# Expert tiles in pairs: blocks of 256 slots of one expert in layers 1 and 2, and the second bias added by VectorE

### Which function is being tuned?

```python
# layer 1 (cut); layer 2 has relu instead of gelu and a softmax over the two best logits
probs = softmax(xf @ gate_w + gate_b)
top2_vals, top2_idx = top_k(probs, 2)
cw = zeros((N, E)).at[arange(N)[:, None], top2_idx].add(top2_vals)
for e in range(8):
    h = gelu(xf @ W1[e] + b1[e])        # 256 -> 512
    y = h @ W2[e] + b2[e]               # 512 -> 256
    out = out + cw[:, e][:, None] * y
# x = x + ffn(layernorm(x)), layer 0 has 32 experts of width 64 and uses one for each node
```

### What was edited?

In layers 1 and 2 an expert's slots are rounded up to 256 instead of 128, which makes 58 tiles, in 29 pairs of one expert. The new class `PairedExperts` takes the place of `Experts` there; layer 0 keeps the old one. The hidden layer of both tiles of a pair is made by products with 256 columns instead of 128. The two bias products of each result are gone; all 8 bias rows lie on all 128 partitions in the place of the selector, and VectorE adds the high half and the bias row, then the low half. The activation buffer `hact` is a single one of 128 x 1024.

```diff
@@ -33,7 +33,8 @@
 def expert_tiles(E, A):
-    n = (A * N + E * (P - 1)) // P
+    w = P if A == 1 else 2 * P
+    n = (A * N + E * (w - 1)) // w * (w // P)
     return n + n % 2
@@ -110,6 +111,7 @@
         al_bc = BIG[:, YG:YG + 512].rearrange("p (i d) -> p i d", i=2)
         gv = BIG[:, YG + 512:YG + 512 + 5 * KT * HEADS].rearrange("p (i n) -> p i n", i=5)
         selE = BIG[:, 16384:16384 + E0 * P // 2].bitcast(F16)
+        b2rows = BIG[:, 16384:16384 + E1 * D]
         rowsf = XX[0:1, 0:NROWS]
         b2f = XX[:, NROWS:NROWS + 4 * D]
         itmp = XX[:, NROWS + 4 * D:NROWS + 4 * D + 512].bitcast(I32)
@@ -154,7 +156,6 @@
         idxs = sb("idxs", [P, JMAX], U32)
         eid = sb("eid", [1, JMAX], I32)
         rt2 = sb("rt2", [1, JMAX + 2, 1])
-        packed = sb("packed", [1, JMAX, 1])
         degs = sb("degs", [P, KT])
         dinv = sb("dinv", [P, KT])
         dtmp = sb("dtmp", [P, 2, KT])
@@ -185,6 +186,7 @@
         rt = R2[:, 7 * LG:7 * LG + 4 * E0].rearrange("p (i e) -> p i e", i=4)
         rti = R2[:, 7 * LG + 4 * E0:7 * LG + 6 * E0].bitcast(I32).rearrange("p (i e) -> p i e", i=2)
         lg = [R2[:, i * LG:(i + 1) * LG] for i in range(8)]
+        packed = R2[0:1, 4 * LG + 640:4 * LG + 640 + JMAX].rearrange("p (j o) -> p j o", o=1)
         diag = XX[:, 0:14 * P].rearrange("p (q c) -> p q c", c=P)
         cwh = X1[:, 0:NP // 2].bitcast(F16)
         cwl = X1[:, NP // 2:NP].bitcast(F16)
@@ -1407,7 +1409,11 @@
                 for s, v in self.prod.freed:
                     sp.wait_ge(s, v)
                 F[self.i].sp(sp)
-                sp.dma_start(selE, io["selE"]).then_inc(self.st["sel"], 16)
+                if self.A == 1:
+                    sp.dma_start(selE, io["selE"]).then_inc(self.st["sel"], 16)
+                else:
+                    b2 = io["b2"][0:self.E, self.i * D:(self.i + 1) * D].rearrange("(o e) d -> o e d", o=1)
+                    sp.dma_start(b2rows.rearrange("p (e d) -> p e d", d=D), b2.to_broadcast([P, self.E, D])).then_inc(self.st["sel"], 16)
                 after(sp, self.prod)
                 W[self.i + 1].sp(sp)
@@ -1531,10 +1537,12 @@
                 link(op)
                 upto = scan(T, S, S2, KT, lambda z, i, j: z[:, i:j, :])
-                link(v.tensor_scalar(rti[:, 0:1, 0:E], upto[:, KT - 1:KT, :], float(P - 1), None, ALU.add))
-                link(v.tensor_scalar(rti[:, 1, 0:E], rti[:, 0, 0:E], 7, None, ALU.logical_shift_right))
+                link(v.tensor_scalar(rti[:, 0:1, 0:E], upto[:, KT - 1:KT, :], float(A * P - 1), None, ALU.add))
+                link(v.tensor_scalar(rti[:, 1, 0:E], rti[:, 0, 0:E], 6 + A, None, ALU.logical_shift_right))
                 tiles = rt[:, 0, 0:E]
                 link(v.tensor_copy(tiles, rti[:, 1, 0:E]))
+                if A == 2:
+                    link(v.tensor_scalar(tiles, tiles, 2.0, None, ALU.mult))
                 ends = scan(tiles, rt[:, 1, 0:E], rt[:, 2, 0:E], E, lambda z, i, j: z[:, i:j])
                 first = rt[:, 3, 0:E]
                 link(v.tensor_tensor(first, ends, tiles, ALU.subtract))
@@ -1639,6 +1647,13 @@
                 v.tensor_copy(many[:, :], many_f[0:1, 2:3]).then_inc(s["ok"], 1)
+        def with_bias(v, s, e, out, both, done):
+            k = dv.inc(v.tensor_tensor(out, both[:, 0:D], b2rows[:, dyn(e * D, D)], ALU.add))
+            v.wait_ge(dv.sem, k)
+            v.tensor_tensor(out, out, both[:, D:2 * D], ALU.add).then_inc(s[done], 1)
         class Experts:
@@ -1816,6 +1831,171 @@
                     if j + 2 < J:
                         low(j + 2)
                     result(j)
+        class PairedExperts:
+            def __init__(self, i, E, hid, b1, func, route):
+                self.i, self.J, self.E, self.HT = i, TILES[E], E, hid // E // P
+                self.Q = self.J // 2
+                J, Q = self.J, self.Q
+                self.st = Stage("seq", **{f"g{u}": 16 * len(range(u, J, 4)) for u in range(4)}, t3=J, xf=J, hm=Q, ha=Q, hi=Q, lo=Q,
+                                ym=J, yo=J, **{f"sc{u}": 16 * len(range(u, J, 4)) for u in range(4)})
+                self.hid, self.b1, self.b2, self.func, self.route = hid, b1, i, func, route
+                self.done = [self.st.end(f"sc{u}") for u in range(4)]
+                self.wh, self.wl = fsplit(4 * hid)
+            xg = X2[:, 0:1024].bitcast(F16).rearrange("p (u n) -> p u n", u=4)
+            xf = X2[:, 1024:2048].bitcast(F16).rearrange("p (u a i n) -> p u a i n", u=2, a=2, i=4)
+            hact = X2[:, 2048:3072].rearrange("p (t n) -> p t n", t=4)
+            hh = X2[:, 3072:4096].bitcast(F16).rearrange("p (u t n) -> p u t n", u=2, t=4)
+            hl = X2[:, 4096:5120].bitcast(F16).rearrange("p (u t n) -> p u t n", u=2, t=4)
+            yo = XX[:, 0:1024].rearrange("p (u n) -> p u n", u=4)
+            def experts(self, eng, q):
+                v = eng.value_load(eid[0:1, 2 * q:2 * q + 1], min_val=0, max_val=self.E ** 3 - 1)
+                return v % self.E, v // self.E ** 2
+            def pool(self, pool):
+                s = self.st
+                for z, n in self.route.indexed:
+                    pool.wait_ge(z, n)
+                after(pool, self.route.prod)
+                def gather(j):
+                    if j >= 4:
+                        s.wait(pool, "t3", j - 3)
+                    pool.indirect_dma_start(self.xg[:, j % 4, :], None, xrows[:, :],
+                                            bass.IndirectOffsetOnAxis(ap=idxg[:, j:j + 1], axis=0)).then_inc(s[f"g{j % 4}"], 16)
+                for j in range(4):
+                    gather(j)
+                W[self.i + 1].pool(pool)
+                after(pool, self.route)
+                for j in range(4, 8):
+                    gather(j)
+                for j in range(self.J):
+                    if j + 8 < self.J:
+                        gather(j + 8)
+                    s.wait(pool, "yo", j + 1)
+                    pool.indirect_dma_start(ys_dram[:, :], bass.IndirectOffsetOnAxis(ap=idxs[:, j:j + 1], axis=0),
+                                            self.yo[:, j % 4, :], None).then_inc(s[f"sc{j % 4}"], 16)
+            def pe(self, pe):
+                after(pe, self.route, F[self.i])
+                s, HT, Q = self.st, self.HT, self.Q
+                W1h = self.wh[:, 0:2 * self.hid].rearrange("p (f h) -> p f h", f=FT)
+                W1l = self.wl[:, 0:2 * self.hid].rearrange("p (f h) -> p f h", f=FT)
+                W2 = BIG[:, 0:4 * self.hid].bitcast(F16).rearrange("p (h x) -> p h x", h=2)[:, :, 2 * self.hid:]
+                at = {}
+                def turn(j):
+                    s.wait(pe, f"g{j % 4}", 16 * (j // 4) + 16)
+                    s.wait(pe, "xf", j - 1)
+                    for i in range(4):
+                        mm = pe.transpose(ps[:, j % 2, 0:D].bitcast(F16)[:, i * P:(i + 1) * P],
+                                          self.xg[:, j % 4, i * P:(i + 1) * P], ident16[:, :])
+                    mm.then_inc(s["t3"], 1)
+                def hidden(q):
+                    u = q % 2
+                    if u == 0:
+                        for i, z in enumerate(self.experts(pe, q)):
+                            at[q + i] = pe.snap(z * (HT * P))
+                    s.wait(pe, "xf", 2 * q + 2)
+                    s.wait(pe, "ha", q - 1)
+                    for t in range(HT):
+                        out = ps[:, 2 + 2 * u + t // 2, t % 2 * 2 * P:(t % 2 + 1) * 2 * P].rearrange("p (a n) -> p a n", a=2)
+                        for f in range(FT):
+                            w = dyn(at[q] + t * P, P)
+                            mm = mm3(pe, out, W1h[:, f, w], W1l[:, f, w], self.xf[:, u, :, f, :], self.xf[:, u, :, 2 + f, :],
+                                     start=f == 0, stop=f == FT - 1)
+                    mm.then_inc(s["hm"], 1)
+                def result(q):
+                    u = q % 2
+                    s.wait(pe, "lo", q + 1)
+                    for a in range(2):
+                        j = 2 * q + a
+                        s.wait(pe, "yo", j - 1)
+                        rows = slice(a * P, (a + 1) * P)
+                        for t in range(HT):
+                            w = W2[:, :, dyn(at[q] * 2 + t * D, D)]
+                            pe.matmul(ps[:, 6 + a, :].rearrange("p (h d) -> p h d", h=2), self.hh[:, u, t, rows], w,
+                                      start=t == 0, stop=False)
+                            mm = pe.matmul(ps[:, 6 + a, 0:D], self.hl[:, u, t, rows], w[:, 0], start=False, stop=t == HT - 1)
+                        mm.then_inc(s["ym"], 1)
+                for j in range(4):
+                    turn(j)
+                hidden(0)
+                for q in range(Q):
+                    if q + 2 < Q:
+                        turn(2 * q + 4)
+                        turn(2 * q + 5)
+                    if q + 1 < Q:
+                        hidden(q + 1)
+                    result(q)
+            def act(self, act):
```

(52 more changed lines are left out.)

### What did one profiled run look like?

How to read it: one execution, slowest core, us unless ns; L and a number is a source line. 1 busy time by engine, 2 the same in 40 slices (tenths; PEclk the granted TensorE clock), 3 DMA queues, 4 the chain that set the end, 5 groups by cost and what they waited for, 6 DMA issues and landing times. The chain is left out here.

```text
span 2603.0 us, 46982 instructions
## 1 busy us (share of the span) xinstructions
PE 2067.1 (79%) x17062; PEld 1388.7 (53%) x17062; DVE 1575.1 (61%) x2950; ACT 1080.4 (42%) x2336; POOL 495.7 (19%) x464
## 2 busy tenths in 40 slices
PE   6899285999999999169956998099944999997497
PEld 3777153788888888156634777076732222222243
DVE  6665754544444566743367886623365999996633
ACT  6454274411111233345536775355542223233354
POOL 0000553000000000564420333654400000000200
PEclk9999596999999999689978999599956999998699
DMA  4998367246464655422234672422232232221001
GB/s 137 327 355 270 98 151 237 96 191 254 179 249 197 240 228 217 127 84 69 66 102 124 174 187 63 148 63 67 62 101 86 86 114 79 85 79 45 16 0 43
DMA packets 211970, 357.69 MB, mean 137 GB/s; under 512 B 18680, under 2 KB 165753, under 8 KB 197050
## 3 DMA queue, kind: packets, MB, share of 16 engines
q1 hardware_dynamic: 189118, 310.39, 35.5%
q0 software_dynamic: 13152, 35.93, 5.1%
q10 hardware_dynamic: 9504, 8.65, 1.0%
HBM read 291.81 MB, written 63.12 MB: 136 GB/s over the span
## 5 line engine op out<-in xcount | busy, mean ns | idle before, releaser
L886 PE MATMUL ps<-R,BIG 128*128 128x256 f16 (+1 forms) x1936 | 532.5, 275 | 23.1 <-DVE BIG L1362 13.4
L887 PE MATMUL ps<-R,BIG 128*128 128x256 f16 x1936 | 528.8, 273 | 0.0
L888 PE MATMUL ps<-R,BIG 128*128 128x256 f16 (+1 forms) x1936 | 528.7, 273 | 0.0
L1804 DVE TENSOR_TENSOR X<-X 128x512 f16<-128x512 f32 (+1 forms) x152 | 84.3, 555 | 322.4 <-ACT X L1785 310.2
L2270 PE MATMUL ps<-BIG 128*64 128x452 f32 x1056 | 234.5, 565 | 35.2 <-DVE BIG L2385 30.9
L886 PEld LDWEIGHTS ps<-R,BIG 128*128 128x128 f16 x1936 | 187.9, 97 | 58.4 <-DVE BIG L1362 13.7
L260 PE MATMUL ps<-X,BIG 128*128 128x128 f16 x904 | 189.6, 227 | 17.3 <-issue 11.5
L887 PEld LDWEIGHTS ps<-R,BIG 128*128 128x128 f16 x1936 | 190.4, 98 | 23.2
L888 PEld LDWEIGHTS ps<-R,BIG 128*128 128x128 f16 x1936 | 188.3, 97 | 26.3
L2385 DVE SCALAR_TENSOR_TENSOR BIG<-BIG 128x904 f32<-128x904 f32 x176 | 192.4, 1156 | 4.8 <-DVE BIG L2380 4.0
L262 PE MATMUL ps<-X,BIG 128*128 128x128 f16 x904 | 190.2, 227 | 1.0 <-issue 0.9
(11 more groups left out here) (347 smaller groups left out, 4496.8 us busy)
## 6 DMA issues: line engine op xcount, KB each, us to landing
BIG<-adj_split SPq DMA_DIRECT2D x66, 1408.0 KB, 12.6
BIG<-in_adjT SPq DMA_DIRECT2D x42, 1408.0 KB, 11.1
adj_split<-BIG SPq DMA_DIRECT2D x22, 1408.0 KB
BIG<-in_adj SPq DMA_DIRECT2D x22, 1408.0 KB, 6.0
BIG<-in_adjT SPq DMA_DIRECT2D x66, 452.0 KB, 3.3
BIG<-in_f SPq DMA_DIRECT2D x88, 256.0 KB, 3.0
BIG<-expert_out SPq DMA_DIRECT2D x44, 256.0 KB, 2.9
rows_split<-row ACTq DMA_DIRECT2D x66, 128.0 KB, 3.3
```

Source lines behind the costliest of these rows:

```text
L886: pe.matmul(out[:, 0:n], pr[:, 0, k, :], h[:, k, 0:n], start=start, stop=False)
L887: pe.matmul(out[:, 0:D], pr[:, 0, k, :], l[:, k, 0:D], start=False, stop=False)
L888: return pe.matmul(out[:, 0:n], pr[:, 1, k, :], h[:, k, 0:n], start=False, stop=stop)
```

### How fast was the old version?

| | |
|---|---|
| time, median of 3 runs | 2597.62 us (2583.33 to 2601.57) |
| the profiled execution | 2605.2 us |
| its span in the profile | 2603.0 us |
| PE busy | 2067.1 us (79%) |
| DVE busy | 1575.1 us (61%) |
| ACT busy | 1080.4 us (42%) |
| POOL busy | 495.7 us (19%) |
| gathers of rows, L1681 | x152 (52 in layer 0, 50 each in layers 1 and 2) |
| scatters of results, L1697 | x100, first at 1140.6 us, last at 1891.8 us |

### What was expected?

TensorE was taken to bound the expert stages: 29 pairs at 5.85 us make scatters about 165 us against 187.5, 22.4 less, minus 1 fill and 2.5 routing: 19 us a layer, 38 for both; 2560 us, range 2535 to 2598.

### Did it help?

The kernel now needs 0.71% more time.

The changed kernel takes 2614.3 us (median of 9 runs, 2613.26 to 2619.88) against 2597.62 us. The ratio is 1.0071, with a 95% interval of 1.0051 to 1.0091: the kernel became a little slower, where 2560 us was forecast. Page of the kernel after: the span, the busy time of each engine, and POOL in 40 slices.

The account below looks back on a forecast made before the run.

Parts of the forecast that it names:

- TensorE's products set the pace: Expert stages of layers 1 and 2: TensorE's products and turns take 5.7 us a pair, 5.85 with some idle issue.
- all engines keep under 5.85: POOL needs 5.1 us a pair: Expert stages: no other engine exceeds 5.85 us a pair; POOL 5.1, ACT about 4.1, DVE about 3.
- The strongest way to the other side: Expert stages: single activation buffer or POOL at 5.1 us holds a pair at 7.2 us, 2635 us in all; slower 0.08.
- the single buffer of activations: Buffer between activation, rounding and subtraction: named as one possible cause of a pair held at 7.2 us.
- The pace of before: Kernel before, layers 1 and 2: TensorE sets the pace, busy 74.33 of 80.00 us, a pair costing 8.0 us.
- The padding: Layers 1 and 2: each expert rounded up to 256 slots, making 58 tiles for 50, 29 pairs.
- the wider routing: Routing for layers 1 and 2: 58 columns and one more operation, costing 2.5 us a layer.
- The fill: Start of each expert stage: four tiles must be turned before the first block, adding about 1 us.

### Why was the prediction wrong?

The forecast was 2560 us, 38 us below the kernel before; 2614.3 us was measured. The main cause: GpSimd's gathers and scatters. In the changed kernel they fill 10.6 of every 13.8 us back to back, and while they do, TensorE's semaphore updates are held and TensorE itself comes to a stop. With the results stored by plain DMAs of SyncE instead of scattered by GpSimd (in the order of the slots, so that later stages read other data of the same size), a pair of tiles fell from 6.90 to 5.67 us and the kernel from 1.0071 to 0.9772 of the time of before; with the gathers of all but the first four tiles left out instead it fell to 0.9804. With the same two edits the kernel before fell only to 0.9832 and 0.9834. So GpSimd cost the changed kernel 1.0 to 1.3 points more than it cost the kernel before, and that is more than the 0.3 to 0.6 points of gain that were left. The ratio of the changed kernel and those of the edits are from different sets of runs; the expert stages in the traces say the same. Without the gathers the two stages are 57.6 us shorter in the changed kernel (212.4 to 182.8 and 209.0 to 181.0 us) and 36.1 us in the kernel before (206.5 to 189.1 and 206.4 to 187.7): the change gains 13.0 us and loses 21.5, which makes the stages 8.5 us longer.

- That TensorE's products set the pace and would take 5.7 us a pair was right as a bound: with GpSimd relieved the trace shows 5.67 us and TensorE busy for 110.00 of 110.00 us. In the changed kernel itself it was wrong: 6.90 us.
- The step that failed was "all engines keep under 5.85: POOL needs 5.1 us a pair". It took an engine with less work than the slowest one for one that costs nothing. Measured, GpSimd's four instructions and their gaps are 5.1 to 5.4 us (a gather that starts during the subtraction of 128 x 1024 takes 1.57 us, not 0.97), and it was not throughput that cost: GpSimd still waits 3.2 us in each 13.8. The cost lies in what it holds up. In the timeline the hidden product's last start is at 1207.80, its semaphore rises at 1211.80, 1.1 us after GpSimd's last gather has ended, ScalarE starts at 1211.99, and the chain behind it (activations 1.6, rounding 1.06, subtraction 1.23 us) then lies open and leaves TensorE without work until 1216.05, 1.5 us after the next product could have started. The pause in the turns before it takes another 1.0 us (1.42 us from the first turn to the next hidden product, 0.44 us undisturbed). The two pauses make 2.5 us for four tiles, 14 times in each of two layers: 69 us, and the kernel gives back 63 us by the times and 78 us (3.0%) by the ratios when the stores go elsewhere.
- "The strongest way to the other side" named GpSimd at 5.1 us without slack, with a pair at 7.2 us and 2635 us in all. It came to 6.90 us and 2614 us. It was the right engine with too small a chance (0.08 for slower), but not by throughput: GpSimd had slack, and the 7.2 us came out of no sum, so that it lay near 6.90 was luck. The other suspect of that sentence, the single buffer of activations, was not it: with two buffers of activations four tiles still took 13.9 us and the kernel 1.0015 of the time of before; a gain of up to 0.6% from the second buffer is neither shown nor ruled out.
- The pace of before was taken as that of TensorE. 8.0 us a pair already had 0.84 us of the same hold in it: with the stores on SyncE it is 7.16 us. The sign was there to be read ahead: idle time of ScalarE of about 3 us in each pair put down to "remote", ahead of a step whose inputs had long been ready.
- The padding was sized right: 58 tiles for 50, alone in the kernel before, added 66.8 us, where 16 tiles of 4.0 us are 64 us and the wider routing 1 us or so a layer. The fill was too small: the first scatter came 21.4 us after the first gather, 18.1 us before, 3.3 us and not 1. The wider routing delayed the first gather of layer 1 by 1.2 us, and 3.1 us more lie between layer 1's last scatter and layer 2's first gather: 4.3 us in all for 5 forecast.
- Summed without GpSimd's hold: 25 pairs of 7.16 us are 179 us, 29 pairs of 5.67 are 164.4 us, 14.6 us a layer, 29 in all; less some 6 for the fill and 4.3 for the routing it is about 19 us. The two kernels with stores by SyncE are 15.7 us apart, and those without gathers 6.6. So even the undisturbed gain was less than half of the 38 us forecast, in the main since 8.0 us was the wrong pace to start from.

A first theory, that TensorE's reads of the expert words hold its updates, fell: with all 15 reads of a stage made ahead of its first product the late updates were still there and the kernel took 1.0053 of the time of before, and the kernel before with its 25 reads moved took 1.0004.

What stays open: by what path GpSimd's indirect DMAs hold TensorE's updates, and why TensorE's products stop as well. Both edits that halve the number of those DMAs free it, so it is not something special to gathers or to scatters. Nor is it the bytes: with the stores on SyncE the same bytes moved at 93 GB/s instead of 77. Whether the same number of indirect DMAs spaced out evenly would free TensorE was not tried.

### What carries over to other kernels?

Ask of an engine off the critical path not only whether its sum of work fits, but how long it runs without a pause: here 5.1 us of indirect DMAs beside 5.7 us of products fitted by the sum, and the pair took 6.90 us. Where a stage gathers and scatters on GpSimd for each tile, see first whether one of the two can be taken off it, and only then make the products cheaper. The plain store used here is a measure of what that brings and not a finished kernel: its rows lie in the order of the slots, and a reader would have to find them there. And where an engine idles for microseconds ahead of a step whose inputs are done, with no releaser that the profile can name, find the missing time before sizing a gain on top of it.

### What did the runs show of the hardware?

- In the changed kernel, while GpSimd issues indirect DMAs back to back (8 in 10.6 us), TensorE's semaphore updates come up to 4.0 us after the last product's start, and in a bunch within 0.3 us; with two issues and then a pause of 3 us they come 0.3 to 0.6 us after it. In the kernel before, four in a row already delayed one update to 2.9 us.
- A gather issued at 1209.69 is 0.97 us long in the profile, and its landing raised the semaphore between 1212.09 and 1212.48. The Trainium skill, page "Perfetto Trace Analysis", section "DMA Instruction — SWDGE (GPSIMD)", says that the reported end is that of descriptor generation and not of the data's movement; the trace agrees.
- A gather that starts while the subtraction of 128 x 1024 is running lasts 1.57 us instead of 0.97 (1201.37, the subtraction runs from 1200.87 to 1202.09). One that is already under way is not lengthened: the scatter that starts at 1205.82, just ahead of the subtraction at 1205.85, lasts 0.99 us. The Trainium skill, page "SBUF — State Buffer", section "Who interferes with whom", has a VectorE instruction with two SBUF inputs contend with a GpSimd one that reads SBUF for a port that one of them locks, and the one that was issued first keeps it; the trace agrees with that order. The same section also infers that making DMA descriptors needs only the write side, which such a two-input instruction leaves free; here it was 0.60 us longer, and the measurement decides. The same section lets TensorE wait for nobody at those ports, so that lock by itself doesn't explain the held updates.
- Fifteen reads of a word from SBUF into TensorE's registers, moved ahead of a stage, moved its first scatter from 21.4 to 27.6 us behind the first gather in layer 1, and from 20.6 to 25.9 us in layer 2, 0.35 to 0.4 us each.
